# Regrouping the output projection's matmuls around the probability transposes, and splitting the load of its weights

## The edit

In every slot with an output projection, one matmul step instead of two stands ahead of the first group of transposes, and two instead of one between the first and the second. The eight 512 KB blocks of the output weights are loaded by eight transfers, two at the end of each of ScalarE's first four slots, instead of two transfers of 2 MB ahead of slot 0. The first output matmul waits for all eight.

```diff
@@ tensor_program, out_proj
                         if w or half:
                             E.wait_ge(a_ao, 2 * w + half)
                         else:
-                            E.wait_ge(d_wo, 32)
+                            E.wait_ge(d_wo, 128)
                             E.wait_ge(v_rm, 32)
@@ tensor_program, the loop over slots
                 lo = 4 * (q % 2)
                 if dense:
-                    out_proj(w, q // 2, lo, lo + 1)
+                    out_proj(w, q // 2, lo)
                 if 1 <= d <= NSLOT:
                     transpose_p(d - 1, 0)
                 if t == 0:
                     remote(6 + q // 2, 2 * (q % 2))
                 if dense:
-                    out_proj(w, q // 2, lo + 2)
+                    out_proj(w, q // 2, lo + 1, lo + 2)
                 if 1 <= d <= NSLOT:
                     transpose_p(d - 1, 1)
@@ scalar_program
             latents_T_out(NT - 1)
-            E.wait_ge(p_grp, NGROUP)
-            E.dma_start(out=wo_a[:], in_=wout_h[:, 0:4]).then_inc(d_wo, 16)
-            E.dma_start(out=wo_b[:], in_=wout_h[:, 4:8]).then_inc(d_wo, 16)
+
+            def load_wout(k):
+                if k == 0:
+                    E.wait_ge(p_grp, NGROUP)
+                E.dma_start(out=(wo_b if k >= 4 else wo_a)[:, k % 4], in_=wout_h[:, k]
+                            ).then_inc(d_wo, 16)
@@ scalar_program, the loop over slots
                 if 1 <= d <= NSLOT:
                     p_out(d - 1, 1)
+                if t == 0:
+                    for k in range(2 * q, 2 * q + 2):
+                        load_wout(k)
                 if q == 0 and first:
```

## The computation

```python
def _L0_attn_ref(x, wq, wk, wv, wgq, wgk, wgv, r_out_w, gate_local_w, gate_remote_w, w_out):
    ...
    local = _local_window_attn(Q, K, V)     # 16 heads of 64, window 256
    ...
    rem = jnp.einsum('bhsn,bhnd->bhsd', lp, GV)      # 64 pooled latents, 8 heads
    rem = rem.transpose(0, 2, 1, 3).reshape(Bx, Sx, LATENT_DIM) @ r_out_w
    ...
    out = gl * local + gr * rem
    out = out.transpose(0, 2, 1, 3).reshape(Bx, Sx, D_MODEL)
    return out @ w_out
...
x = L0_attn_x                                        # (8, 2048, 1024)
x = x + _layernorm(_L0_attn_ref(_layernorm(x, axis=-1), ...), axis=-1)
x = x + _layernorm(_L0_ffn_ref(_layernorm(x, axis=-1), ...), axis=-1)   # ternary 1024 x 1024
return x
```

## Where the time went without the edit

| | before |
|---|---|
| time, median of 2 runs | 1518.59 us (1517.82 to 1519.37) |
| profiled execution, its own time | 1519.37 us |
| its span, slowest core (core 0) | 1517.8 us |
| spans of cores 0, 1, 6, 7 | 1517.8, 1515.1, 1517.5, 1516.9 us |
| spans of cores 2, 3, 4, 5 | 1489.6, 1487.7, 1488.4, 1488.6 us |
| TensorE busy on core 0 | 1456.8 us, 96% |
| TensorE busy, 890 to 985 us | 84.45 of 95 us, granted clock 0.95 |
| TensorE busy, 985 to 1455 us | 467.92 of 470 us, granted clock 1.00 |
| TensorE busy, 1455 to 1518 us | 40.87 of 63 us, granted clock 0.76 |
| VectorE, ScalarE, GpSimd busy, 985 to 1455 us | 337.19, 227.44, 284.15 us |

### Profiler output for the unedited kernel

How to read it: one execution, slowest core, us unless ns; L and a number is a source line. 1 busy time by engine, 2 the same in 40 slices (tenths; PEclk the granted TensorE clock), 3 DMA queues, 4 the chain that set the end, 5 groups by cost and what they waited for, 6 DMA issues and landing times.

```text
span 1517.8 us, 21007 instructions; the slowest of 8 cores (1487.7 to 1517.8 us)
## 1 busy us (share of the span) xinstructions
PE 1456.8 (96%) x6808; PEld 795.6 (52%) x6808; DVE 582.4 (38%) x1254; ACT 386.9 (25%) x1067; POOL 331.7 (22%) x290
## 2 busy tenths in 40 slices
PE   4999999999999999999999998999999999999994
PEld 2444444446454445554554555566666666666651
DVE  5433440030000001221211123567777777777664
ACT  2111110000021011110101011444455455455432
POOL 0000000000000000000000011656656666656631
PEclk9988888999999999999999998999999999999996
DMA  9433010344127112423212244322232222233101
GB/s 272 122 107 87 28 34 28 88 127 136 37 90 194 35 39 60 125 84 118 75 51 77 77 126 127 109 70 71 85 105 92 85 84 84 86 92 109 52 29 42
DMA packets 73082, 134.39 MB, mean 89 GB/s; under 512 B 5264, under 2 KB 46992, under 8 KB 71952
## 3 DMA queue, kind: packets, MB, share of 16 engines
q1 hardware_dynamic: 33136, 101.60, 22.0%
q10 hardware_dynamic: 39840, 31.46, 6.7%
HBM read 88.87 MB, written 44.17 MB: 88 GB/s over the span
## 4 chain that ended last, share of the span: by engine, by line
PE 94%; DMA 2%; DVE 1%; ACT 1%; issue 1%; ACTq 0%; POOLq 0%; DVEq 0%; SPq 0%
PE ppS L443 31%; PE pp L645 15%; PE ppS L499 15%; PE ppS L585 6%; PE pp L625 6%; PE pp L510 5%; PE pp L548 4%; PE pp L600 4%; PE pp L667 4%; DMA rem_d<-rst 1%; PE pp L430 1%; PE pp L464 1%; PE pp L658 1%; PE ppS L483 0%; DVE small L709 0%
## 5 line engine op out<-in xcount | busy, mean ns | idle before, releaser
L1179 POOL TENSOR_SCALAR Pb<-Pb,small 128x256 f32<-128x256 f32 (+1 forms) x256 | 261.8, 1038 | 1137.7 <-DVE small L862 1137.7
L443 PE MATMUL ppS<-hfm,wqs 128*128 128x512 f32 x512 | 250.8, 655 | 6.1 <-ACT hfm L989 6.1
L443 PE MATMUL ppS<-hfm,wks 128*128 128x512 f32 x512 | 220.4, 592 | 0.0
L1106 ACT ACTIVATE Pb<-ppS,small 128x256 f32<-128x256 f32 (+1 forms) x256 | 117.9, 468 | 251.8 <-DVE small L851 246.5
L443 PEld LDWEIGHTS ppS<-hfm,wqs 128*128 128x128 f32 x512 | 105.9, 209 | 141.1 <-issue 141.1
L443 PEld LDWEIGHTS ppS<-hfm,wks 128*128 128x128 f32 x512 | 97.1, 190 | 122.3 <-issue 122.3
L794 DVE COPY gtmp<-pp 128x32 f32<-128x32 f32 x14 | 2.7, 191 | 374.1 <-PE pp L510 374.1
L998 ACT COPY stage<-ppS 128x512 f32<-128x512 f32 x64 | 37.5, 586 | 424.0 <-PE ppS L499 224.4
L645 PE MATMUL pp<-wob,mix 128*128 128x512 f32 x256 | 128.2, 605 | 1.0 <-DVE mix L880 1.0
L645 PE MATMUL pp<-woa,mix 128*128 128x512 f32 x256 | 128.6, 606 | 0.0
L499 PE MATMUL ppS<-wv0s,hfm 128*128 128x512 f32 x256 | 112.8, 593 | 0.0
(11 more groups left out here) (110 smaller groups left out, 1521.0 us busy)
## 6 DMA issues: line engine op xcount, KB each, us to landing
xr<-x SPq DMA_DIRECT2D x16, 512.0 KB, 4.9
q_d<-stage ACTq DMA_DIRECT2D x32, 256.0 KB, 2.3
k_d<-stage ACTq DMA_DIRECT2D x32, 256.0 KB, 2.4
v_d<-stage ACTq DMA_DIRECT2D x32, 256.0 KB, 2.5
grb<-gr_d SPq DMA_DIRECT2D x16, 512.0 KB, 7.7
rem_d<-rst SPq DMA_DIRECT2D x32, 256.0 KB, 2.6
kring<-k_d SPq DMA_DIRECT2D x16, 512.0 KB, 3.7
vring<-v_d SPq DMA_DIRECT2D x16, 512.0 KB, 6.0
```

The lines of the kernel that those rows point to most:

```text
L443: i = E.matmul(bank[:], w[:, m, k], hfm[:, tb, k], start=(k == 0), stop=(k == 7))
L1106: E.activation(Pb[d % 2][:, j, 256 - n:256], ppS[:, j, 384 - n:384], AF.Exp, bias=col(c_nm + 4 * (d % 2) + j), accum_out=col(c_l + 4 * (d ...
L1179: i = E.tensor_scalar(Pb[d % 2][:, j, 256 - n:256], Pb[d % 2][:, j, 256 - n:256], col(c_r + 4 * (d % 2) + j), None, OP.mult)
```

## Measured

The edit saved 1.0% of the run time.

| | before | after |
|---|---|---|
| time, median | 1519.2 us (12 runs) | 1505.48 us (13 runs) |
| ratio, 95% interval | 1 | 0.9899 (0.9883 to 0.9914) |
| the same in us, from 1518.6 | | 15.3 us less, 1503.3 us |
| mean of the cores at a granted clock of 0.985 or more | 1488.9 us (76 cores) | 1471.6 us (54 cores) |
| mean of the cores at a granted clock of 0.966 to 0.974 | 1514.4 us (32 cores) | 1499.1 us (34 cores) |

A forecast was written before the change was run, and what follows sets the result against it. TensorE, busy 96% of the span, was taken to bound the kernel. 1518.6 us less 8 us ahead of the attention slots and 12 us in the slots gave 1498.5 us, range 1491 to 1508.

The forecast's parts named there:

- 12 us less in the slots: 61 slots with output matmuls and transposes: two matmul steps cover ScalarE's copy, each slot loses 0.19 to 0.21 us.
- 8 us less in the first tile: Ahead of the attention slots: 10.5 us of gate wait and slow matmuls removed, about 2 us of new wait given back.
- the copy's start 0.3 us after the end of the transposes: Between transpose groups: 0.59 us copy starting 0.3 us late, about 1.0 us with signal, against a 0.86 us matmul step.
- with 1 MB per slot the store should land before it is missed: First gated remote block's store, 20.69 us beside two 2 MB weight loads: lands in time, removing 7.5 + 3.0 us.
- the wait of the slowest core, 7.5 us: First tile: TensorE stands 7.53 us while VectorE waits for the first gated block's store; claimed to go.
- 3.0 us of slower matmuls: First tile, after the gate's wait: 16 matmuls take 6.58 us where the following 16 take 3.62; claimed to go.
- The new wait for the last weights: First output matmul: last 1 MB issued about 4 us before, needs some 5 us, so about 2 us of wait.
- The rival: Weights land 15 us late, TensorE's clock falls, copy still late: nothing gained, near 1524 us; no chance of its own given.

## Afterwards

### Why the prediction was right in direction and size, and where it missed

The forecast was 1498.5 us, from 1491 to 1508, by 12 us less in the slots and 8 us less in the first tile. The kernel went from 1518.6 to 1503.3 us, ratio 0.9899 (0.9883 to 0.9914).

**Main cause: the second group of transposes no longer waits for ScalarE's copy.** Both groups of a slot go through one PSUM bank. With one matmul step of 0.86 us between them, the copy was late, and TensorE lost about 0.2 us per slot. With two steps, 1.72 us, it is hidden; the second group takes 0.44 us instead of 0.63, and a slot 7.94 us instead of 8.15. With this order alone the part from the first output matmul to the end took 561.8 us instead of 574.2: 12.4 us less, about two thirds of the 18 us that one core gained in all, and the kernel had a ratio of 0.989 (0.9799 to 0.9982). The forecast for this term was 12 us, from 61 slots of 0.2 us, and it held, though the first of the 61 had nothing to lose (below).

**How late the copy was, the forecast had misread.** It had put the copy's start 0.3 us after the end of the transposes, and so the way from their end to the next group at about 1.0 us. The timeline of core 0 before has it so (start us, us, what):

```profile
1206.97 0.60 PE L600 MATMUL pp<-identt,Pb 128*128 128x128 f32 x4
1207.41 1.02 PE L645 MATMUL pp<-wob,mix 128*128 128x512 f32 x2
1207.72 0.59 ACT L1116 COPY PTa<-pp 128x512 f32<-128x512 f32 x1 [0.61 <-PE pp L600]
1208.45 0.63 PE L600 MATMUL pp<-identt,Pb 128*128 128x128 f32 x4
```

The transposes end at 1207.57 us, the copy starts 0.15 us later, takes 0.59 us, and TensorE starts 0.14 us behind it: 0.88 us, the same to 0.01 us in 49 of 50 slots of this core between 1000 and 1440 us. That is only 0.02 us more than the step of 0.86 us, and yet 0.2 us are lost. The reason is in the same lines: where TensorE does not wait, each group of matmuls starts before the one ahead of it is over (1207.41 against 1207.57, 0.16 us). The second group could have started at about 1208.27 us and started at 1208.45. The 0.3 us belong to the new order, where the copy starts 0.26 to 0.43 us after the transposes, since two exponentials come first. So the forecast of 0.2 us per slot was right because it was taken from the two groups in the chain, 0.63 against 0.44 us, and not from the copy's own times.

**That it is the copy, and not a cost of TensorE's own**, was shown by lengthening it: with one more copy ahead of the real one the old order lost 29.1 us, 0.49 us in each of 60 slots, and the new order 2. The trace of before says the same in slot 4, the first of the 61, in which only two transposes a group are made and the copy has half its size (0.37 us, so 0.66 us in all). Its chain of waits on core 0:

```profile
942.52 1.91 PE pp L645 x4
944.43 0.22 PE pp L600 x2
944.65 0.86 PE pp L645 x2
945.51 0.22 PE pp L600 x2
945.73 0.86 PE pp L645 x2
```

Here the second group takes what the first takes, 0.22 us, at the same distance of one step. This wait was hard to see in the old profile: TensorE counts as busy for 467.92 of 470 us there, and the views list 1.1 us of waits for this copy. It showed only as a difference between two equal groups in the chain.

**The step that failed: "with 1 MB per slot the store should land before it is missed".** The store of the first gated block had taken 18.1 us on average over the cores, beside 4 MB of weights; with 1 MB beside it, it took 13.4 us, 10.6 to 17.0. On four of eight cores TensorE still waited for it, up to 3.9 us, and on that core the next 16 matmuls took 6.48 us instead of 3.62, at a granted clock of 0.56: most of the time at 1.2 of 2.4 GHz. Before, it had been 0.55 behind the 7.5 us of wait; behind the waits of 1.1 us or less the clock stayed at 1.00. The forecast had counted the weights as the only thing in the way. There were also 2 MB ahead of the store in its own queue (1 MB of gates, 1 MB of remote tiles). With that 1 MB of remote tiles behind the stores, it took 8.2 us; with no weights in the first slot, 7.8 us; in both no core waited.

The cut from 4 MB to 1 MB bought only 4.7 us for a reason that these numbers fit, though no run isolates it: if the two queues share the engines evenly, the store with 2.25 MB up to and including itself in its own queue meets at most 2.25 MB of the other, so 4.5 MB before, 3.25 MB after, 2.25 MB in either variant. With the 4 us or so between the issue of the gates and that of the store added, the times of 18.1, 13.4 and about 8 us are then 4.9 to 5.4 us for each MB, an estimate from these rows. The Trainium skill, "DMA: Bandwidth & Descriptors", section "Queues, rings and completion order", states that each DMA engine goes round its queues packet by packet. The traces agree in so far as a megabyte taken from either queue saved about the same, 5.2 and 5.6 us.

**The size of this term.** The forecast took the wait of the slowest core, 7.5 us, and its 3.0 us of slower matmuls after it for all cores. Over the eight cores before, the wait was 6.2 us (4.8 to 7.5) and the slower matmuls cost 2.3 us (16 of them in 5.1 to 6.7 us, against 3.62). After, 0.8 us and 0.4 us were left. The new wait for the last weights was put at 2 us and is 1.4 us (0.7 to 2.6). On three cores TensorE also waited 0.8 to 1.4 us for a copy that was late behind the second store, 0.4 us over the eight. So 5.4 + 1.9 - 1.4 - 0.4 = 5.5 us, and the stretch shrank by 5.8: 8 us had been forecast. The rest of 0.3 us is a slow stretch of two cores before (31 matmuls in 9.4 us instead of 8.3) that no core had after.

**The whole.** The two terms make 18 us, and 17.9 us is what separates the like cores of the two traces. Over all runs the cores at full clock gained 17.3 us. The metric shows 15.3 us; the slowest of the cores at a clock of 0.966 to 0.974 sets it, and those gained 15.3 us on average too (1514.4 to 1499.1). Why these gained 2 us less was not settled, and their mean is hardly known to 2 us: 18 such cores of the kernel before average 1516.1 us in eight executions and 14 of them 1512.3 us in seven later ones. The gate's wait that is left on some cores can be a part of it. With that wait gone, by remote tiles behind the stores, such cores average 1497.5 us (8 cores), 1.6 us less, where the cores at full clock have 0.9 us less.

**The rival did not come.** It had the last weights 15 us late, TensorE's clock lower in that wait, and the copy still late because ScalarE's exponentials now stand ahead of it. The weights were waited for 2.6 us at most. The exponentials do come first (the copy starts at 1197.06 us in a slot where the transposes end at 1196.67), but the copy ends at 1197.64 us, so that TensorE could go on at 1197.78, and the second group starts at 1198.23.

### What to carry to other kernels

Where one buffer goes back and forth between TensorE and another engine, put more independent matmul work between its two uses than the whole round takes (here the round of 0.15 + 0.59 + 0.14 = 0.88 us needed about 0.16 us more than its own length to cost nothing, and one step was 0.86 us), and look for the missing part in the chain, by comparing equal groups: a row of busy shares does not show it. When a transfer is late, count what lies ahead of it in its own queue before the other queues are thinned out, and take the size of a wait from all cores, not from the slowest alone.

### What the runs showed of the hardware that was not expected

- Which cores set the time was decided in the first 300 us in the trace before, and so for cores 0 to 3 of the trace after. In the trace before, two cores of each die had a granted clock of 0.80 to 0.81 from 100 to 200 us and 0.90 from 200 to 300 us, and the other two 0.98 and 1.00; the first reach the last stage some 26 us later. The windows 100 to 200 us of cores 6 and 5 before (busy us and instructions of PE, PEld, DVE, ACT, POOL; granted clock; DMA share; GB/s):

```profile
100.00:200.00 100.00, 98.16 (x222) 44.65 (x221) 31.91 (x42) 13.92 (x31) 0.00 (x0) 0.80 0.18 60
...
100.00:200.00 100.00, 97.98 (x267) 46.31 (x266) 42.73 (x56) 18.06 (x41) 0.00 (x0) 0.98 0.21 66
```

  The Trainium skill, "TensorE: Matmul & The Clock Gate", section "Seeing it yourself", states a peak-current limiter that takes a whole die to 13/16 of the clock, 0.81, once a third core on it starts dense matmuls, and holds it while the load lasts. Here the level is seen, but in this trace on two of the four cores of a die, and it is over by 300 us though the matmuls go on (clock 1.00 on core 0 from 300 to 890 us); for this case the measurement decides. In one execution of the changed kernel (1762.77 us) all four cores of a die did average 0.81 over their whole spans.
- An idle time of 2.1 us, the same on all cores, was followed by a slow stretch on a few only. In the run with late remote tiles, core 2 and core 3 both stood 2.1 to 2.2 us ahead of the first scores; the next 31 matmuls took 13.16 us on core 2, where the granted clock was 0.62 (so at 1.2 of 2.4 GHz for most of the time), and 8.33 us on core 3, where it was 1.00. That is 4.8 us on one core by chance, nearly as much as the whole first-tile gain of 5.8 us. The timelines of core 2 and core 3:

```profile
868.52 13.16 PE L548 MATMUL pp<-lpT,Gp 128*128 128x256 f32 x31
...
868.75 8.33 PE L548 MATMUL pp<-lpT,Gp 128*128 128x256 f32 x31
```

- Two ScalarE copies of 128x512 in a row start 0.48 us apart though each takes 0.59 us, so one more of them costs 0.48.
